# Attention maxima in three PSUM banks, one-tensor multipliers, and a chain that starts four slots earlier

## What was changed

Six things move together. (1) The maxima go through three banks in turn, `ps[0]`, `ps[1]` and the old bank 5 (`max_bank`); `maxima` of a slot waits for the e = 0 reduction of the slot before and the e = 1 reduction of the slot before that. (2) What used bank 5 in the attention turns goes to banks 6 and 7; the shift parts go to partitions 64 to 127 of `m4`, named bank 8. (3) `entries` is cut into two halves, in slots 3 and 5 of turn 1, and the wait of SP in front of the write of v covers both. (4) The two one-column multipliers (L765, L800) become `tensor_scalar` with a one-tensor input. (5) GpSimd makes all shift parts; its `split(2)` goes behind the second shift of batch 0. (6) The chain takes a step in all slots of turn -1, four steps sooner everywhere; the exponential's first products go to slots 3, 5, 7 of turn 3, and one square goes from turn 3 to turn 6.

```diff
+        shared[8] = m4[64:128, :]
+        max_bank = [ps[0], ps[1], shared[5]]
...
         def chain_steps(t, n):
-            at = PROLOGUE_STEPS + (t + 1) * NS + n - NS // 2
-            return range(at, at + 1) if (t, n) >= (-1, NS // 2) and at < CHAIN else range(0)
+            at = PROLOGUE_STEPS + (t + 1) * NS + n
+            return range(at, at + 1)
...
-            at = PROLOGUE_STEPS + NS // 2 + B * NS + (FIRST_STEPS + TAIL_STEPS * t if t >= 0 else 0) + i
+            at = PROLOGUE_STEPS + (B + 1) * NS + (FIRST_STEPS + TAIL_STEPS * t if t >= 0 else 0) + i
...
-        for t in range(EXPM, B):
-            for n in ((7,) if t == EXPM else (3, 5, 7) if t < B - 1 else (3, 4, 5, 7)):
+        for t in range(EXPM + 1, B):
+            for n in ((3, 5, 7) if t < B - 2 else (1, 3, 5, 7)):
...
-        TURNED = [(0, 7), (1, 6), (2, 5), (3, 5), (4, 5), (6, 5), (7, 5), (7, 6)]
+        TURNED = [(0, 7), (1, 6), (2, 6), (3, 7), (4, 6), (5, 7), (7, 6), (7, 7)]
...
+            def entries(half, bank):
+                if half == 0:
+                    await_drain(pe, "wrT", 6)
+                    await_drain(pe, "wrT", 7)
+                m = claim(pe, bank, "v", half)
+                for part, (a, w) in enumerate(((siluT_a, wrT_a), (siluT_b, wrT_b))):
+                    for i in (2 * half, 2 * half + 1):
+                        last = mm(m[32 * i:32 * i + B, 0:NV // 4], a[:, :], w[:, NV // 4 * i:NV // 4 * i + NV // 4], start=(part == 0), stop=(part == 1))
+                filled(last, "v", half)
...
             def maxima(b, n):
-                if u:
+                if u == 1:
+                    await_drain(pe, "qk01", 1)
+                if u > 1:
+                    pe.wait_ge(s("max1_done"), u - 1)
+                if u > 0:
                     pe.wait_ge(s("max0_done"), u)
-                    pe.wait_ge(s("max1_done"), u)
-                        ins = mm(ps[e][:, L * i:L * i + L], qs[64 * e:64 * e + KS, b % 3, 2 * g + i, 128 * lt:128 * lt + 128],
+                        ins = mm(max_bank[(2 * u + e) % 3][:, L * i:L * i + L], qs[64 * e:64 * e + KS, b % 3, 2 * g + i, 128 * lt:128 * lt + 128],
...
             def turn_a(t):
-                            by_token(t - 1, 1, 5)
+                            by_token(t - 1, 1, 6)
-                            channels(t - 1, 5)
+                            channels(t - 1, 6)
-                            shift(t + 1, 0, 5)
+                            shift(t + 1, 0, 8)
-                        square(SQUARES[t, n], 5)
+                        square(SQUARES[t, n], 7)
-                    if t == 1 and n == 3:
-                        entries(5)
+                    if t == 1 and n in (3, 5):
+                        entries(n // 2 - 1, 7)
...
-                then(nc.vector.scalar_tensor_tensor(out=gp[:, 1:2], in0=gm[:, k:k + 1], scalar=gp[:, 0:1], in1=below[:, k:k + 1], op0=ALU.mult, op1=ALU.mult))
+                then(nc.vector.tensor_scalar(gp[:, 1:2], gm[:, k:k + 1], gp[:, 0:1], below[:, k:k + 1], ALU.mult, ALU.mult))
...
-                then(nc.vector.tensor_tensor(piv[:, 1:2], piv[:, 0:1], qst[:, k:k + 1], ALU.mult))
+                then(nc.vector.tensor_scalar(piv[:, 1:2], qst[:, k:k + 1], piv[:, 0:1], None, ALU.mult))
...
                 if t == 1:
                     sp.wait_ge(s("up_zeroed"), 1)
                     await_drain(sp, "v", 0)
+                    await_drain(sp, "v", 1)
...
             for t in range(-1, B):
-                if t > 0:
+                if t >= 0:
                     shift(t, 1)
+                if t == 0:
+                    split(2)
                 if t >= 0:
                     normalise(t + 3)
...
-                if real(t + 3):
+                if t >= 0 and real(t + 3):
                     split(t + 3)
```

More of the change, by code:

```diff
@@ L198, in cond_seq_program @@
         place = {}
-        count = {4: 0, 5: 0, 6: 0, 7: 0}
+        count = {4: 0, 5: 0, 6: 0, 7: 0, 8: 0}
         def claim(pe, bank, name, b):
@@ L293, in basis @@
                     pe.wait_ge(s("qt_ready"), 1)
+                    pe.wait_ge(s("bank8_drained"), count[8])
                     tr(m4[:, 0:R], qt[0:R, 0:128], ident[0:R, 0:R])
@@ L539, in turn_a @@
                         if n == 4:
-                            shift(0, 0, 5)
+                            shift(0, 0, 8)
                     if n == 0 and real(t - 1):
@@ L544, in turn_a @@
                         if real(t):
-                            shift(t, 1, 5)
+                            shift(t, 1, 8)
                         if real(t - 1):
@@ L560, in turn_a @@
                         if t == EXPM:
[L561 removed]
+                            transpose_upper(7)
                     if n == 4:
@@ L579, in turn_a @@
                     if (t, n) in SQUARES:
-                        square(SQUARES[t, n], 5)
+                        square(SQUARES[t, n], 7)
+                    if n == 7 and t == EXPM:
+                        times_square(7)
                     if n == 7 and real(t - 1):
@@ L1006, in turn_a @@
                             by_token(t - 1, 0)
-                        if t == EXPM:
-                            generator()
                     if n == 2 and real(t - 1):
                         by_token(t - 1, 1)
-                    if n == 3:
-                        if t == -1:
-                            shift(0, 0)
-                        if t == EXPM:
-                            polynomial()
+                    if n == 3 and t == EXPM:
+                        generator()
+                    if n == 5 and t == EXPM:
+                        polynomial()
                     if n == 4 and real(t - 2):
@@ L1021, in turn_a @@
                         nc.vector.memset(vsb[:, 0:1], 0.0).then_inc(s("v_ready"), 1)
-                    if n == 5 and t == EXPM:
+                    if n == 7 and t == EXPM:
                         exponential_of_scaled()
@@ L1025, in turn_a @@
                         squared(SQUARES[t, n])
-                    if n == 7 and t == -1:
-                        shift(0, 1)
             silu_of_cond()
@@ L1130, in wrT, with v_quarters @@
                                        m[0:k, 0:4 * VP].rearrange("k (r p) -> k r p", p=VP)), "wrT", j)
-            def v_quarters():
-                m = await_fill(act, "v", 0)
-                for i in range(4):
+            def v_quarters(half):
+                m = await_fill(act, "v", half)
+                for i in (2 * half, 2 * half + 1):
                     ins = nc.scalar.copy(vsb[:, 1 + 504 * i:505 + 504 * i], m[32 * i:32 * i + B, 0:504])
-                drained(ins, "v", 0)
+                drained(ins, "v", half)
             def high_part(name, b, c0, n):
@@ L1253, in turn_a @@
                                 wrT(j)
-                    if t == 1 and n == 3:
-                        v_quarters()
+                    if t == 1 and n in (3, 5):
+                        v_quarters(n // 2 - 1)
                     if t == 2 and n < 6:
@@ L1585, in _ @@
                     added("proj", t - 2, res[:, :, :], "x1_ready")
-                if t >= 0 and real(t + 1):
-                    shift(t + 1, 0)
                 if t == BASIS_TURN:
                     basis_norms()
+                if real(t + 1):
+                    shift(t + 1, 0)
                 if real(t - 2):
```

26 lines of the change are left out of this document (5 added, 21 removed).

## The computation

```python
# layer 0: H = 16 heads of D = 9 channels, FF = 576
ada = silu(c) @ W_ada + b_ada                      # six vectors of 144 per batch
h = layernorm(x) * (1 + scale_msa) + shift_msa
scores = einsum('blhd,bmhd->bhlm', q * D**-0.5, k)  # 256 x 256 per batch and head
x = x + gate_msa * (softmax(scores) @ v @ W_proj + b_proj)
h = layernorm(x) * (1 + scale_mlp) + shift_mlp
x = x + gate_mlp * (gelu(h @ W_fc1 + b_fc1) @ W_fc2 + b_fc2)
# layer 1: P is 144 x 64
U, _ = qr(P)
v = silu(cond) @ W.T + b                            # 2016 entries per batch
A = skew matrix (64 x 64) of v;  R = expm(A)
z = x @ U;  out = x + (z @ R - z) @ U.T
```

## Baseline

| what | value |
|---|---|
| median of three runs | 350.19 us |
| the profiled execution's own time | 352.32 us |
| its span, first to last instruction | 350.5 us |
| busy: TensorE (PE) | 288.3 us (82%) |
| busy: VectorE (DVE) | 244.1 us (70%) |
| busy: ScalarE (ACT) | 145.0 us (41%) |
| busy: GpSimd (POOL) | 120.3 us (34%) |
| chain that ended last, by engine | PE 48%, DVE 40%, issue 6% |
| chain that ended last, largest line | DVE L958 15% |
| mean granted TensorE clock | 0.974 |

### Profiler output for the unedited kernel

One profiled execution on the slowest core, in us unless ns is written; L12 is line 12 of the kernel. 1 busy time (PEld: TensorE's weight loads), 2 busy tenths in 40 slices (PEclk: granted clock), 3 DMA queues, 4 the chain that ended last, 5 costly groups with the idle time before them and its releaser, 6 DMA issues.

```text
span 350.5 us, 7754 instructions
## 1 busy us (share of the span) xinstructions
PE 288.3 (82%) x2717; PEld 175.1 (50%) x2717; DVE 244.1 (70%) x762; ACT 145.0 (41%) x270; POOL 120.3 (34%) x307
## 2 busy tenths in 40 slices
PE   2897877598987877879888879888987999999774
PEld 1333443254434443545455545555756666666662
DVE  6758656866767888976888978986565555665541
ACT  2212102377776474544455554555431332122211
POOL 6730820700602639333525316233043433310010
PEclk9999999999899999987999999999999999999995
DMA  4924230231551232220221210000000000000013
GB/s 124 287 61 137 57 91 9 51 79 37 131 160 29 60 88 46 56 74 17 67 75 34 72 52 3 4 2 3 2 2 1 1 2 0 3 0 2 0 35 102
DMA packets 20285, 18.00 MB, mean 51 GB/s; under 512 B 3541, under 2 KB 18087, under 8 KB 20122
## 3 DMA queue, kind: packets, MB, share of 16 engines
q1 hardware_dynamic: 19314, 16.31, 17.2%
q10 hardware_dynamic: 934, 1.21, 1.2%
HBM read 12.32 MB, written 4.81 MB: 49 GB/s over the span
## 4 chain that ended last, share of the span: by engine, by line
PE 48%; DVE 40%; issue 6%; ACT 3%; POOL 1%; DMA 0%; DVEq 0%; ACTq 0%; POOLq 0%
DVE nm L958 15%; PE ps L463 6%; PE m L497 6%; DVE gp L765 5%; PE pst L277 4%; PE m L299 4%; PE m L672 4%; PE m L283 3%; DVE gm L766 3%; PE pst L394 3%; PE pst L484 3%; DVE qst L801 2%; DVE piv L800 2%; PE pst L278 2%; DVE pm L795 2%
## 5 line engine op out<-in xcount | busy, mean ns | idle before, releaser
L958 DVE TENSOR_REDUCE nm<-ps 128x2 f32<-128x512 f32 x128 | 87.6, 688 | 33.2 <-PE ps L463 29.2
L1196 ACT ACTIVATE pex<-pst 128x1024 f32<-128x1024 f32 x64 | 65.6, 1025 | 28.2 <-PE pst L484 24.3
L463 PE MATMUL ps<-ks,qs 54*128 54x256 bf16 x256 | 28.1, 297 | 27.0 <-DVE nm L958 26.3
L497 PE MATMUL m<-pex,ve 128*32 128x256 f32 x512 | 36.0, 401 | 0.0
L795 DVE TENSOR_SCALAR pm<-m 64x1 f32<-64x1 f32 x64 | 13.6, 212 | 29.0 <-PE m L299 28.4
L1518 POOL TENSOR_TENSOR xin<-xin,res 128x288 f32<-128x288 f32 x16 | 12.7, 793 | 59.0 <-DVE res L987 59.0
L463 PEld LDWEIGHTS ps<-ks,qs 54*128 54x128 bf16 x256 | 10.3, 98 | 41.5 <-issue 36.8
L283 PE MATMUL m<-gm,ident 64*64 64x65 f32 x126 | 24.0, 278 | 7.0 <-DVE gm L766 3.9
L484 PE MATMUL pst<-qs,ks 56*128 56x256 bf16 x256 | 26.3, 284 | 1.4 <-ACT pex L1196 1.2
L283 PEld LDWEIGHTS m<-gm,ident 64*64 64x64 f32 x126 | 14.1, 157 | 26.3 <-issue 19.1
L1496 POOL TENSOR_TENSOR qkr<-qk,parts 96x768 f32<-96x768 f32 x6 | 9.8, 1637 | 46.5 <-ACT parts L1177 34.0
(11 more groups left out here) (253 smaller groups left out, 572.7 us busy)
## 6 DMA issues: line engine op xcount, KB each, us to landing
scr_qk<-parts SPq DMA_DIRECT2D x24, 144.0 KB, 2.0
qs<-scr_qk SPq DMA_DIRECT2D x96, 36.0 KB
ks<-scr_qk SPq DMA_DIRECT2D x72, 36.0 KB
gates<-scr_ada SPq DMA_DIRECT2D x2, 576.0 KB, 6.1
out_dram<-xin SPq DMA_DIRECT2D x8, 144.0 KB, 2.0
wr<-in_L_cond_W_dram SPq DMA_DIRECT2D x1, 1134.0 KB
xin<-in_x_dram SPq DMA_DIRECT2D x1, 864.0 KB, 5.4
ks<-scr_qk ACTq DMA_DIRECT2D x24, 36.0 KB
```

The lines of the kernel that those rows point to most:

```text
L463: ins = mm(ps[e][:, L * i:L * i + L], qs[64 * e:64 * e + KS, b % 3, 2 * g + i, 128 * lt:128 * lt + 128], ks[64 * e:64 * e + KS, b % 3, 2 * ...
L497: last = mm(m[32 * j:32 * j + 32, 0:L], ve[:, t % 3, mt, 4 * g + j, :], pex[:, n % 4, 2 * e + i, :], start=(mt == 0), stop=(mt == LT - 1))
L958: nc.vector.tensor_reduce(nm[:, lt, e, 2 * g:2 * g + 2], ps[e][:, :].rearrange("p (h l) -> p h l", h=2), AX.X, ALU.max, negate=True).then_ ...
L1196: nc.scalar.activation(pex[:, n % 4, :, :], pst[0][:, :, :], ACT.Exp, scale=ATT_SCALE).then_inc(s("exp_done"), 1)
```

## A guess before measuring

TensorE and VectorE were taken to wait for each other in a ring, neither full. Each turn was bounded by its busier engine; terms summed to -18.6 us, from a median of 350.2 to 331.6, predicted as 332 us, range 325 to 340.

## Measured

Change in run time: -4.0%.

The changed kernel takes 336.97 us (median of four runs, 335.27 to 338.65) against 351.16 us for the kernel before on the same chip: a ratio of 0.9595, interval 0.9531 to 0.966. Faster, by 14.2 us; forecast were 18.2 (332 us, range 325 to 340). The experiments ran in three batches, each on another chip, so kernels are compared by their ratio to the kernel before.

What follows compares the result with a forecast made beforehand.

Steps and rivals of the forecast that it cites:

- my narrower 325 to 337: Whole kernel: the main forecast case, given 62%, inside the wider range of 325 to 340 us.
- turn -1: VectorE's shift, a stalled multiplier and ring waits go, four eliminations come in: sum -4.2 us.
- turn 3: One square leaves, a VectorE stall goes, the exponential's products bring two waits: 24.2 us, -4.6.
- turns 4 to 6: Stalls go, a square comes in, reflections replace four eliminations: 64.9 us for 66.88, -2.0.
- Part 1: Maxima: a third bank removes the 0.56 us idle in a quiet slot; its share is about 12 of 18.6 us.
- The sign that was to prove me wrong: Waits showing up again under other names, in front of L497, L504 or the exponentials.
- Part 2: VectorE's one-column multipliers: 8.4 us of stalls behind GpSimd go, at an elimination price of 0.21 us, bounds 0.15 and 0.25.
- The rival of stalls in the one-tensor form: Multipliers: the new form still stalls behind GpSimd, costing 7.1 us, 339 us in all; chance 13%.
- Part 5: Turn 1: scores(2, 0) stands some 3.5 us behind SP's queue; -0.6 us with it, 4.1 gained without.
- Part 9: MLP turns: fewer reflections -1.4, signs' wait gone -1.3, waits for reflections +1.4 at most, stalls give back about 1.0: -2.3 us.
- Part 10: TensorE's clock: the 3.5 us of standing in turn 1 may bring one more stretch at the lower level, +0.8 us.
- The rival that ends slower: Banks 6 and 7: a bank ring replaces the maxima ring, 26 places costing 18 us, 361.6 us at worst; chance 5%.

Runs made afterwards that it cites:

- sp_order: Changed kernel, but in turn 1 SP writes the first shift rows of batch 2 ahead of v's write and read-backs; ratio to the kernel before 0.9496.
- tail_refl: pool_sp2's kernel with GpSimd's last split operation and turn 3's upper-row selection moved behind the shift, and the old multiplier in the reflections alone; ratio 0.9291.
- the reorderings: Edits of sp_order and pool_parts, plus GpSimd's last split operation and turn 3's selection moved behind the shift, on the changed kernel; ratio 0.9317 with new multipliers.
- old_mult: Changed kernel with both old multipliers, that of the eliminations and that of the reflections; ratio to the kernel before 0.9644.
- tail_old: Changed kernel with all of the reorderings and both old multipliers; ratio to the kernel before 0.9621.
- chain_late: Changed kernel with the chain starting in slot 4 of turn -1 as before, four steps later from there on; ratio to the kernel before 0.9639.
- pool_sp2: Changed kernel with the edits of sp_order and pool_parts together, the same kernel as pool_sp on another chip; ratio to the kernel before 0.9381.
- pool_parts: Changed kernel, but GpSimd makes the four parts of the first MLP weight in turn 5 instead of turn 2, SP stacking them there; ratio 0.9553.
- two_banks: Changed kernel without the third bank's use: a slot's maxima wait for both reductions of the slot before; ratio to the kernel before 0.9867.
- after: The changed kernel unaltered, in its profiled execution of the first comparison, which took 336.5 us; ratio to the kernel before 0.9595.
- pool_sp: Changed kernel with the edits of sp_order and pool_parts together, the same kernel as pool_sp2 on another chip; ratio to the kernel before 0.9412.

## Review

### Why the prediction was right, and where it was not

The direction and the mechanism were right, and the time lay in the range, 5 us above the 332 forecast and at the upper end of my narrower 325 to 337. Against the two profiled executions (334.8 - 350.5 = -15.7 us):

| part | forecast | profile | with its waits removed |
|---|---|---|---|
| before the first maxima | 0 | -2.0 | 0 (start-up) |
| turn -1 | -4.2 | -4.7 | -4.5 (sp_order) |
| turn 0 | -2.4 | -3.4 | -1.3 (sp_order) |
| turn 1 | -0.6 | +1.8 | -1.1 (sp_order) |
| turn 2 | -3.3 | -2.4 | -3.5 (tail_refl) |
| turn 3 | -4.6 | -2.3 | -7.2 (tail_refl) |
| turns 4 to 6 | -2.0 | -3.5 | -3.5 (sp_order) |
| turn 7 | 0 | -0.1 | -0.1 |
| MLP | -2.3 | +0.9 | -1.5 (sp_order) |
| clock | +0.8 | in the rows above | |

The last column takes each turn from an execution without the wait, the clock stretch or the early start that stood in it. In turn 3 the kernel before had 6.8 us at the lower clock and tail_refl none, so the -7.2 holds that too. The forecast missed by +2.4, +2.3 and +3.2 us in turns 1 and 3 and the MLP turns, and by -2.0, -1.0 and -1.5 before the first maxima, in turn 0 and in turns 4 to 6: the total owes something to errors that cancel.

**Part 1, the third bank.** Right in mechanism and size: idle time 0.9 us (forecast under 10), quiet slots 2.01 us (2.0 to 2.1), two thirds of the gain. Wrong for turn 3 was its sentence "What comes late next is VectorE itself": there GpSimd was late next, and the turn is 2.3 us shorter, not 4. I had added up VectorE and TensorE for every turn, and GpSimd only in turn -1: in turn 2 it has 3.9 us of weight parts, 4.1 of split and 0.7 of selection in one row, and my own row showed it busy 13.78 of 23.09 us. With 3 us less in the turn, the shift at its end could not be on time. This is the step that failed in turn 3, 2.93 us and a stretch at the lower clock. Two of my signs missed, the 4 us in turn 3 and the multiplier's mean (265 ns, not under 230). The sign that was to prove me wrong, waits under other names, came true in part: in front of L509 (L497 before) TensorE now waits 3.1 us for the squares and 1.8 for ScalarE.

**Part 2, the multipliers.** That the stalls go was right; the price, 265 ns, was mis-sized by 55 ns, 2.7 us over 49 eliminations where VectorE is the bound, and outside my bounds of 0.15 and 0.25 us. L812 with one pointer and L777 with two differ by 61 ns, so the missing row would have been one with two pointers. The worth of this part hung on the other waits as well, which I had not seen: 0.5 points here, 3.0 behind the reorderings. The rule of the Trainium skill that I drew on (SBUF — State Buffer, Who interferes with whom) agrees with the stalls that old_mult and tail_old bring back. The rival of stalls in the one-tensor form is out, with 126 multipliers in the changed kernel within 3 ns of their median, 42 of them beside a GpSimd operation.

**Part 5, turn 1.** The queue was foreseen: scores(2, 0) stood 2.58 us (forecast 3.5, between 2.5 and 4.5), and sp_order removed it. But "without it the turn would gain 4.1" was 3 us too much: without it the turn gains 1.1. A gain of 4.1 would have left 20.7 us, and TensorE alone works 21.00 there, with 2.6 us of other waits beside it. I had read the turn before by the waits in it and not by TensorE's work, which is its floor.

**Part 9, the MLP turns.** The signs' wait went, and came back in chain_late at 1.3 us. In the profiled execution a stretch at the lower clock took more than was gained. Where the lower clock comes only at their end, as in the kernel before, these turns take 99.72 and 99.68 us (sp_order and pool_sp2), -1.5 us; 0.8 us less than forecast; the experiments don't say where that went.

**Part 10, the clock.** I gave it 0.8 us for one stretch. Ahead of the one at the end, the profiled execution has three, 20.5 us in all at half the speed, where the kernel before had two of 3.4 and 6.8 us. Two hang on the stands. In the table's ten profiles TensorE stands 2.5 to 3.0 us at the higher level of the clock eight times, five times before scores(2, 0) and three times at the second shift of batch 3, and each time a stretch at 0.5 begins between 1.4 us before the end of the stand and 1.6 us after it. pool_parts and pool_sp2 stand 1.5 us at that shift, and the stretch comes there too; two_banks, old_mult, tail_refl and tail_old don't stand there, and have no such stretch in turn 3. The Trainium skill (TensorE: Matmul & The Clock Gate, Part 1) says that a monitor sets the clock by how busy TensorE has been; these stands agree with it.

Stands of about 1.5 us go either way. One opens the MLP turns in every profile, TensorE's wait for VectorE (the changed kernel's row):

```profile
PE pst L426 <- DVE res L989: 1.6, 1, 1.6
```

In two_banks, old_mult, pool_parts, chain_late and tail_old a stretch at 0.5 begins 1.0 to 2.1 us behind it, at 250 to 268 us; in the kernel before, sp_order, pool_sp2 and tail_refl none does before the end. In the changed kernel the stand ends at 250.98 and the stretch comes only at 305.74. What decides it stays open.

**The rival that ends slower,** a ring around bank 7, exists with 8 waits behind a square, 3.1 us in total, where I had 26 places and 18 us. (My "0.5 us a place" does not come out of my own terms: 6.6 / 26 is 0.25 us a place with the bank's share gone, 18.6 / 26 is 0.7 with it kept. The 3.1 us are under both sums.) None of the experiments tried to remove it, nor to undo the halves of `entries` or the move of the exponential's products alone.

**What was luck.** In after, chain_late and pool_sp2 the first reduction comes at 40.0 to 40.5 us, in the others at about 42, and TensorE rises to the full clock at 55 to 58 us, where it is there for good only at 67 to 73 in the others; turn 0 is about 2 us shorter with it. It changes between executions of one kernel (pool_sp has the late start, pool_sp2 the early one), and the kernel before was profiled with the late start. So a part of the -15.7 us is not the change's; the measured 14.2 us of the medians is the better number.

### What to carry to other kernels

When a ring between two engines is broken, write down for every engine, also one that is busy a third of the time, what it must finish by the end of the shortened turn: the next wait is with the one that had the most work just there. An edit that gains little may be worth much behind another one (here 0.5 and 0.2 points alone, about 3 together), so an edit that removes work should be judged again after the next wait is gone. In these runs every stand of TensorE of 2.5 to 3.0 us at the higher clock was paid twice, by itself and by a stretch at the lower clock with it; those of 1.5 us sometimes.
